# The transposed one-hots of two attention stages compare with a column in PSUM, spread over 512 columns, instead of a scalar operand

## The chip, the cores and the metric

The kernel runs on one core of a Trainium2 chip. The metric is the time of one execution in microseconds (us) on the device. The kernel before takes 9498.83 us as the median of three runs (9497.66 to 9503.5).

## The reference

A graph network over 6250 nodes and 206250 edges sorted by destination. Two mesh convolutions come first; then an attention layer and an edge-aware attention layer (GAT), and these two are where the change lies. For each edge the attention layers need the row of its source node (a gather), the row of its destination node, a softmax over the edges of one destination, and a sum of weighted values per destination:

```python
logits = (q[dst] * k[src]).sum(-1) * scale + (edge_attr @ ew + eb)
pe = jnp.exp(logits - amax[dst])
w = pe / jnp.clip(ssum[dst], 1e-06)
o = jax.ops.segment_sum(w[:, :, None] * v[src], dst, num_segments=n)
...
e = _leaky_relu(e_src[src] + e_dst[dst])
a = _edge_softmax(e, dst, n)
h_neigh = jax.ops.segment_sum(a[:, :, None] * h_src[src], dst, num_segments=n)
h_edge = (X_edge @ W_edge.T).reshape(-1, H, D)
e2 = _leaky_relu(jnp.einsum('ehd,hd->eh', h_edge, attn_edge) + e_dst[dst])
h_edge_agg = jax.ops.segment_sum(_edge_softmax(e2, dst, n)[:, :, None] * h_edge, dst, num_segments=n)
```

## The kernel before, in words

The edges are cut into tiles of 128, quads of four tiles (512 edges) and batches of four quads. There are 101 batches, so 404 quads and 1616 tiles. Since the edges are sorted, the destinations of a tile lie in a window of 128 nodes, and an edge's *place* is its destination's number within that window. `attention_edges` writes out one stage; it is called twice, for the attention stage (tile names that begin with `attn_`) and for the GAT stage (`gat_`). Each engine has its own program, written out in order, and waits on semaphores. In each stage:

- POOL (`gather`, L900) issues one indirect DMA for each tile, which gathers the rows of the tile's 128 source nodes into `gath`. There are 12 quad buffers. Before the first tile of a quad it waits until VectorE has used the quad 12 before (`val_ready`).
- VectorE's `one_hot_T` (L1099) builds for each quad a transposed one-hot `hotT`: partition p, column e is 1 where the place of edge e is p. It compares the places (bf16, in SBUF, the same row in every partition) with the partition's own number.
- TensorE multiplies `hotT` with the window of node rows, which spreads the destination's values over the edges: into `p_q` (L938) in the attention stage, and in the GAT stage into `p_edge` (L921 and L923, in two halves of two tiles each, `score_edges`).
- In the attention stage VectorE multiplies `p_q` with the gathered keys and sums (`score`, L1107 and L1113). In the GAT stage ScalarE copies each half of `p_edge` to `edge` (`keep_edges`, L1010), and VectorE makes the logits of a whole batch from `edge` and `gath` once the last half is copied (`logits`, L1126 to L1131).
- A running maximum (L1145 to L1151), an exponent on ScalarE and two transposes on TensorE make the weights (`weights`, L1159 to L1161). They lie in a PSUM bank, `p_vec`, as does a row of the numbers 0 to 127 (`iota`).
- VectorE's `weigh` builds the one-hot `hot` (L1169) and the weighted values `val` (L1176), in the GAT stage also `val_e` (L1181, named `rows` in the profile, whose memory it borrows). TensorE's `sum_up` multiplies them (L959, L968, L973), and ScalarE adds the sums' columns to the results (`copies`, L1029 and L1032).

The stages are pipelined over batches: while batch b is weighed and summed, batch b+2 is scored. VectorE's order within a step is set by these lines of `step`:

```python
                    if after and k == 0:
                        one_hot_T(after, 0)
                    if after and k + 1 < BQ:
                        one_hot_T(after, k + 1)
                    weigh(b, k)
                    if after and not gat:
                        score(after, k)
```

So at quad 0 of a step two transposed one-hots stand ahead of `weigh`, at quads 1 and 2 one, at quad 3 none. In the GAT stage the step before ends with `logits`. TensorE's order in a GAT step is, for each quad: half 0 of `score_edges` of batch b+2, the sums, half 1, the sums of the edge part, the small sums. ScalarE's is: copy half 0, the `copies` of the quad before (24 and 3 instructions), copy half 1.

Of the kernel before, what the change touches and what calls it, by code (L numbers as in the profile page):

```python
# [7 lines left out]
ALU, ACT, AX = mybir.AluOpType, mybir.ActivationFunctionType, mybir.AxisListType  # L8
# [3 lines left out]
P = 128  # L12
# [15 lines left out]
BQ = TB // QT  # L28
QE, EB = QT * P, TB * P
# [39 lines left out]
def done(eng, sem, n):  # L69

    if not isinstance(n, int) or n > 0:
        eng.wait_ge(sem, n + HEAD)
# [39 lines left out]
def bc(ap, shape):  # L112
    return ap.to_broadcast(shape)
# [639 lines left out]
def attention_edges(nc, gat, w, C, D, acc, first, acc_e, first_e, small, first_small):  # L753
# [8 lines left out]
    LQ = BQ if gat else RB * BQ  # L762
    with Stage(nc, "gat" if gat else "attn") as st:
# [8 lines left out]
        if gat:  # L772
            spare = C["plan"][:, WQ * QE:WQ * QE + LQ * QE // 2].bitcast(BF16)
            places = spare.rearrange("p (q e) -> p q e", e=QE)
        else:
            places = st.sb("places", [P, LQ, QE], BF16)
        hotT = st.sb("hotT", [P, PQ, QE])
# [27 lines left out]
        p_vec = st.ps("p_vec", [P, 512])  # L805
        iota, run_max = p_vec[:, 0:P], p_vec[:, P:2 * P]
        wts = p_vec[:, 2 * P:3 * P].rearrange("p (t s) -> p t s", s=NS)

        early_landed = [st.sem(f"early_landed{c}") for c in range(RB)]
        late_landed = [st.sem(f"late_landed{c}") for c in range(RB)]  # L810
# [5 lines left out]
        iota_made, wts_made = st.sem("iota_made"), st.sem("wts_made")  # L816
# [17 lines left out]
        def _(sp):  # L834
            def early(b):
# [4 lines left out]
                sp.dma_start(starts_in[:, b.c, :], w["n0_b"][:, bass.ds(b.i * TB, TB)]).then_inc(early_landed[b.c], 16)  # L840

            def fetch(b, nxt, _):
                if gat:
                    if nxt:
                        early(nxt)
                    sp.wait_ge(early_landed[b.c], FIRST + b.q * EARLY)
                    _, starts = nc.values_load_multi_w_load_instructions(
                        starts_in[0:1, b.c, :], engines=(SP_ENGINE,), min_val=0, max_val=N,
                        skip_runtime_bounds_check_because="destinations are node numbers")
                else:  # L850
                    starts = starts_of(nc, C, SP_ENGINE, b)

                    done(sp, hotT_ready, (b.i - RB + 1) * BQ)
                    done(sp, scored, (b.i - RB + 1) * BQ)
                    sp.dma_start(places[:, b.c * BQ:(b.c + 1) * BQ, :].rearrange("p q e -> p (q e)"),
                                 places_of(D, b.i * EB, EB)).then_inc(places_landed[b.c], 16)
                    sp.dma_start(*edge_rows(ea[:, b.c, :], w, b)).then_inc(places_landed[b.c], 16)
# [32 lines left out]
        @block.gpsimd  # L890
        def _(pool):
            def gather(b, *_):
                if gat and b.q:
                    pool.wait_ge(early_landed[b.c], FIRST + b.q * EARLY)
                for k in range(BQ):
                    done(pool, val_ready, b.quad(k) - GQ + 1)
                    for t in range(QT):
                        n = k * QT + t
                        rows = idx[:, b.c, n:n + 1] if gat else C["src"][:, b.i * TB + n:b.i * TB + n + 1]
                        pool.indirect_dma_start(  # L900
                            gath[:, b.c * BQ + k, t, :], None, table, bass.IndirectOffsetOnAxis(ap=rows, axis=0))\
                            .then_inc(gath_landed[b.c * BQ + k], 16)
            run_batches(pool, gather)
# [173 lines left out]
        def _(dve):  # L1077
# [8 lines left out]

            nc.vector.memset(sm[:, :, :, :], 0.0).then_inc(sm_cleared, 1)
            nc.vector.tensor_copy(iota, C["iota_row"][:, :]).then_inc(iota_made, 1)
            dve.wait_ge(sm_cleared, 1)
            dve.wait_ge(iota_made, 1)  # L1090

            def one_hot_T(b, k):

                if gat:
                    dve.wait_ge(places_landed[k], (b.i + 1) * 16)
                elif k == 0:
                    dve.wait_ge(places_landed[b.c], (b.q + 1) * 2 * 16)
                done(dve, scored, HS * (b.quad(k) - PQ + 1))
                nc.vector.tensor_scalar(hotT[:, k, :], places[:, (b.c * BQ + k) % LQ, :], C["iota_col"][:, 0:1], None, ALU.is_equal)\  # L1099
                  .then_inc(hotT_ready, 1)  # L1100

            def score(b, k):
# [83 lines left out]
            def step(b, nxt, after):  # L1186
                for k in range(BQ):
# [7 lines that stand above are left out]
                    if nxt and k == 0:  # L1195
                        against_maxima(nxt)
                if nxt:
                    weights(nxt)
                if after:
                    logits(after)  # L1200
            for b in (Batch(0, 0), Batch(0, 1)):
                for k in range(BQ):
                    one_hot_T(b, k)
                    if not gat:
                        score(b, k)
                if b.c == 0:
                    nc.vector.memset(small[:, :], 0.0)
                    nc.vector.memset(first_small[:, :], 0.0)
                elif gat:
                    nc.vector.memset(acc_e[:, :], 0.0)  # L1210
                    nc.vector.memset(first_e[:, :], 0.0).then_inc(cleared, 1)
                logits(b)
                if b.c == 0:
                    nc.vector.memset(first[:, :], 0.0)
                    nc.vector.memset(acc[:, :], 0.0).then_inc(cleared, 1)
                    against_maxima(b)
                    weights(b)
# [619 lines left out]
def build(nc, w, out):  # L1837

    with ExitStack() as ctx:
# [39 lines left out]
        with nc.sbuf_tensor("acc2", [P, NW], F32) as acc, nc.sbuf_tensor("first2", [P, TP], F32) as first, \  # L1879
                nc.sbuf_tensor("small", [SMW, NW], F32) as small, nc.sbuf_tensor("first_small", [SMW, TP], F32) as first_small:  # L1880
            attention_edges(nc, False, w, C, D, acc, first, None, None, small, first_small)
            fold(nc, "fold3", w, C, D["fold3"], first, None, first_small, [0])
            node_stage(nc, "attn", w, C, D, cnt, acc, None, small, out)
            with nc.sbuf_tensor("acc_e", [P, NW], F32) as acc_e, nc.sbuf_tensor("first_e", [P, TP], F32) as first_e:
                attention_edges(nc, True, w, C, D, acc, first, acc_e, first_e, small, first_small)
                fold(nc, "fold4", w, C, D["fold4"], first, first_e, first_small, [1, 2])
                node_stage(nc, "gat", w, C, D, cnt, acc, acc_e, small, out)
# [39 lines left out]
```

## Time and profile before

| | |
|---|---|
| Median of three runs | 9498.83 us (9497.66 to 9503.5) |
| The profiled execution's own time | 9485.96 us |
| Its span | 9484.3 us |
| Busy: PE, DVE, ACT, POOL | 76%, 70%, 44%, 69% of the span |
| First and last gather of the attention stage | 4851.3 and 6888.8 us |
| First and last gather of the GAT stage | 7218.3 and 9255.4 us |

Times in the rows are microseconds from the start of the span, unless marked ns. PE is TensorE's matmul, PEld its weight load, DVE VectorE, ACT ScalarE, POOL GpSimd, SPq the queue from which SyncE issues DMAs. A row names the line of the kernel, the engine, the operation and the tiles (out<-in). What stands behind "<-" in brackets is what ended the idle time before an instruction; "issue" is idle time for which the profile shows no releaser. The duration of an instruction on VectorE is longer than the distance to the next one's start, so both are read below. Shares of busy time are means over stages with different limits; the two attention stages are read by themselves.

### The profile page before, as it was taken

The page shows a single profiled execution, that of the slowest core. Times are in us where ns is not written, and L with a number is a line of the kernel's source. Part 1 is how long each engine was busy: PE and PEld are TensorE (multiplying, and loading weights), DVE is VectorE, ACT ScalarE, POOL GpSimd, SP SyncE. Part 2 cuts the span into 40 slices and gives each one's busy share as a digit, 9 for nine tenths or more (in the row PEclk, how much of TensorE's full clock was granted, in tenths as well). Part 3 has the DMA queues.
Part 4 walks back from the last instruction along what each step waited for, and adds up shares of the span by engine and source line. Part 5 has one row for each costly group of instructions (what it writes and reads, how often), then busy time and mean ns, then how long its engine had stood idle before and what let it go on. Part 6 is the DMA issues. An engine that isn't in the chain of part 4 may idle for free. (4 is left out here: it accounts for less than half of the span.)

```text
span 9484.3 us, 177103 instructions
## 1 busy us (share of the span) xinstructions
PE 7248.4 (76%) x44314; PEld 5824.4 (61%) x44314; DVE 6653.2 (70%) x13926; ACT 4194.0 (44%) x19386; POOL 6545.8 (69%) x6618
## 2 busy tenths in 40 slices
PE   2777777777577777777657777777746999999994
PEld 2555555555455555555546666666635999999993
DVE  5778777777677778878776666666665555555556
ACT  0455555555355555555413333333322555555552
POOL 5777777777377777777537777777704777777770
PEclk7999999999798999999879888898866999999996
DMA  5444444443344444444356666666624666666663
GB/s 138 132 126 126 126 126 126 127 127 108 88 128 126 127 127 128 126 126 126 87 163 193 192 192 190 191 194 192 190 72 107 146 145 145 145 145 146 145 146 90
DMA packets 1667933, 1322.98 MB, mean 139 GB/s; under 512 B 578730, under 2 KB 1444339, under 8 KB 1666782
## 3 DMA queue, kind: packets, MB, share of 16 engines
q1 hardware_dynamic: 1427212, 770.46, 29.6%
q0 software_dynamic: 237088, 539.87, 21.9%
q8 instruction: 360, 5.90, 0.3%
q14 instruction: 663, 5.43, 0.2%
q10 hardware_dynamic: 2610, 1.32, 0.1%
HBM read 1250.67 MB, written 60.09 MB: 138 GB/s over the span
## 5 line engine op out<-in xcount | busy, mean ns | idle before, releaser
L533 POOL DMA_INDIRECT conv_gath<-b,plan x3232 | 3336.0, 1032 | 1148.7 <-issue 979.9
L900 POOL DMA_INDIRECT gat_gath<-g,idx x1616 | 1541.0, 954 | 738.6 <-issue 491.8
L900 POOL DMA_INDIRECT attn_gath<-kv,plan x1616 | 1542.1, 954 | 677.2 <-issue 482.7
L605 ACT ACTIVATE acc<-conv_sums,acc 128x1 f32 x3232 | 847.2, 262 | 1727.3 <-PE conv_sums L567 1359.7
L558 PE MATMUL conv_z<-conv_gath,ident 128*128 128x512 f32 x1616 | 917.1, 651 | 632.5 <-DMA conv_gath<-b,plan 631.3
L567 PEld LDWEIGHTS conv_sums<-conv_hot,conv_m 128*128 128x128 f32 x6464 | 956.2, 224 | 621.2 <-ACT conv_m L614 403.8
L567 PE MATMUL conv_sums<-conv_hot,conv_m 128*128 128x128 f32 x6464 | 1005.1, 313 | 359.8 <-ACT conv_m L614 359.8
L555 PEld LDWEIGHTS conv_z<-conv_win,conv_hotT 128*128 128x128 f32 x6464 | 925.1, 206 | 457.2 <-issue 457.2
L650 DVE TENSOR_REDUCE conv_var<-conv_sq 128x32 f32<-128x512 f32 x808 | 549.6, 680 | 775.1 <-ACT conv_sq L597 775.0
L1029 ACT COPY small<-attn_smalls 40x127 f32 x1616 | 417.6, 258 | 1311.5 <-PE attn_smalls L973 1273.2
L551 PE MATMUL conv_z<-conv_wblock,conv_ea 128*128 128x512 f32 x1616 | 938.8, 666 | 34.2 <-DVE conv_hotT L643 33.3
L555 PE MATMUL conv_z<-conv_win,conv_hotT 128*128 128x128 f32 x6464 | 911.8, 287 | 0.0
L607 ACT COPY acc<-conv_sums 128x127 f32 x3232 | 838.5, 259 | 5.5
L921 PE MATMUL gat_p_edge<-weta,plan 128*128 128x136 f32 x3232 | 729.4, 313 | 34.2 <-DMA plan<-in_xeT 18.5
L959 PE MATMUL attn_sums<-attn_hot,attn_val 128*128 128x128 f32 x3232 | 526.4, 314 | 257.8 <-DVE attn_val L1176 252.9
L1107 DVE TENSOR_TENSOR attn_prod<-attn_p_q,attn_gath 128x512 f32<-128x512 f32 x404 | 279.0, 691 | 619.4 <-DMA attn_gath<-kv,plan 520.6
L1010 ACT COPY gat_edge<-gat_p_edge 128x272 f32<-128x272 f32 x808 | 323.1, 400 | 837.1 <-PE gat_p_edge L923 680.6
L558 PEld LDWEIGHTS conv_z<-conv_gath,ident 128*128 128x128 f32 x1616 | 253.9, 198 | 706.1 <-DMA conv_gath<-b,plan 705.6
L614 ACT ACTIVATE conv_m<-conv_u 128x512 f32<-128x512 f32 x808 | 514.0, 636 | 366.1 <-DVE conv_u L703 231.7
L959 PEld LDWEIGHTS attn_sums<-attn_hot,attn_val 128*128 128x128 f32 x3232 | 460.4, 220 | 312.7 <-DVE attn_val L1176 309.8
L682 DVE TENSOR_TENSOR conv_hot<-iota_row,conv_cols 128x512 f32<-128x512 bf16 x808 | 550.8, 682 | 47.3 <-PE conv_sums L567 47.0
L703 DVE TENSOR_TENSOR conv_u<-conv_u,rows 128x512 f32<-128x512 f32 x808 | 557.6, 690 | 21.0
(361 smaller groups left out, 15443.7 us busy)
## 6 DMA issues: line engine op xcount, KB each, us to landing
conv_win<-a SPq DMA_DIRECT2D x3232, 64.0 KB
conv_places<-places SPq DMA_DIRECT2D x202, 512.0 KB
attn_win<-q SPq DMA_DIRECT2D x1616, 64.0 KB
plan<-in_xeT SPq DMA_DIRECT2D x404, 256.0 KB
conv_gath<-b,plan POOLq DMA_INDIRECT x3232
attn_places<-places SPq DMA_DIRECT2D x101, 512.0 KB
plan<-places SPq DMA_DIRECT2D x404, 128.0 KB
attn_gath<-kv,plan POOLq DMA_INDIRECT x1616
```

Of the source, the lines that this page charges most:

```text
L533: pool.indirect_dma_start(gath[:, b.c * BQ + k, t, :], None, b_table, bass.IndirectOffsetOnAxis(ap=C["src"][:, b.quad(k) * QT + t:b.quad(k ...
L551: nc.tensor.matmul(zb[:, :], ea[:, b.c, :], wblock[:, k * QT:(k + 1) * QT, :].rearrange("p t f -> p (t f)"), start=True, stop=False, skip_ ...
L555: nc.tensor.matmul(zb[:, t * P:(t + 1) * P], hotT[:, s6, t * P:(t + 1) * P], win[:, s12, t, :], start=False, stop=False, skip_group_check= ...
L558: mm = nc.tensor.matmul(zb[:, :], C["ident"][:, :], gath[:, s12, :, :].rearrange("p t f -> p (t f)"), start=False, stop=True, skip_group_c ...
L567: mm = nc.tensor.matmul(sums[so][:, t * P:(t + 1) * P], m[:, k, t * P:(t + 1) * P], hot[:, k, t, :], start=True, stop=True)
L605: act.activation(acc[:, bass.ds(n0, 1)], sums[so][:, t * P:t * P + 1], ACT.Identity, bias=acc[:, bass.ds(n0, 1)]).then_inc(placed, 1)
L607: act.copy(acc[:, bass.ds(n0 + 1, P - 1)], sums[so][:, t * P + 1:(t + 1) * P]).then_inc(placed, 1)
L682: nc.vector.tensor_tensor(hot[:, k, :, :], bc(C["iota_row"][:, :].unsqueeze(1), [P, QT, P]), bc(cols[:, b.i % RC, k * QT:(k + 1) * QT].uns ...
L703: nc.vector.tensor_tensor(ut, ut, bc(beta.unsqueeze(1), [P, QT, P]), ALU.add).then_inc(u_ready, 1)
L900: pool.indirect_dma_start(gath[:, b.c * BQ + k, t, :], None, table, bass.IndirectOffsetOnAxis(ap=rows, axis=0))\
L921: nc.tensor.matmul(et, xeT[:, s4, e], C["weta"][:, :], start=True, stop=False, skip_group_check=True)
L959: mm = nc.tensor.matmul(sums[so][:, t * P:(t + 1) * P], val[:, s2, t, :], hot[:, s2, t, :], start=True, stop=True)
```

## The change

`p_vec` has a free column, and it takes a copy of the partition numbers `iota_col`, made once at the start of each stage. The transposed one-hot is then a comparison of two tensors, the places in SBUF and this column in PSUM with a step of zero over the 512 columns, instead of a comparison of one tensor with a scalar that is read per partition from SBUF. It applies to the two attention stages alone; the two convolutions keep their own `one_hot_T` (L643). No instruction changes its place on any engine, apart from the copy that is added.

```diff
@@ -805,6 +805,7 @@
         p_vec = st.ps("p_vec", [P, 512])
         iota, run_max = p_vec[:, 0:P], p_vec[:, P:2 * P]
         wts = p_vec[:, 2 * P:3 * P].rearrange("p (t s) -> p t s", s=NS)
+        own_node = p_vec[:, 3 * P:3 * P + 1]
 
         early_landed = [st.sem(f"early_landed{c}") for c in range(RB)]
         late_landed = [st.sem(f"late_landed{c}") for c in range(RB)]
@@ -1086,8 +1087,9 @@
 
             nc.vector.memset(sm[:, :, :, :], 0.0).then_inc(sm_cleared, 1)
             nc.vector.tensor_copy(iota, C["iota_row"][:, :]).then_inc(iota_made, 1)
+            nc.vector.tensor_copy(own_node, C["iota_col"][:, :]).then_inc(iota_made, 1)
             dve.wait_ge(sm_cleared, 1)
-            dve.wait_ge(iota_made, 1)
+            dve.wait_ge(iota_made, 2)
 
             def one_hot_T(b, k):
 
@@ -1096,7 +1098,7 @@
                 elif k == 0:
                     dve.wait_ge(places_landed[b.c], (b.q + 1) * 2 * 16)
                 done(dve, scored, HS * (b.quad(k) - PQ + 1))
-                nc.vector.tensor_scalar(hotT[:, k, :], places[:, (b.c * BQ + k) % LQ, :], C["iota_col"][:, 0:1], None, ALU.is_equal)\
+                nc.vector.tensor_tensor(hotT[:, k, :], places[:, (b.c * BQ + k) % LQ, :], bc(own_node, [P, QE]), ALU.is_equal)\
                   .then_inc(hotT_ready, 1)
 
             def score(b, k):
```

## Rows read from the trace of the kernel before

**Rows 1.** Windows of the two stages: busy us of PE, PEld, DVE, ACT, POOL.
```profile
4900.00:6850.00 1950.00, 1449.58 (x9800) 1250.28 (x9801) 1339.70 (x2625) 667.18 (x3962) 1474.64 (x1546) 0.90 0.67 192
7250.00:9250.00 2000.00, 1949.59 (x16015) 1804.14 (x16016) 1115.00 (x2463) 1120.16 (x6743) 1511.99 (x1586) 0.99 0.63 145
```

**Rows 2.** Tile attn_gath: durations min/median/max in ns; idle time before its instructions, times.
```profile
L900 POOL DMA_INDIRECT attn_gath<-kv,plan x1616: 942/946/1211, 4851.3 to 6888.8; - x180
...
  DMA attn_gath<-kv,plan: 520.6, 294
...
  DVE attn_val L1176: 13.7, 31
```

**Rows 3.** Tile gat_gath, the same view.
```profile
L900 POOL DMA_INDIRECT gat_gath<-g,idx x1616: 939/944/1224, 7218.3 to 9255.4; - x180
...
L1126 DVE TENSOR_TENSOR gat_logit<-gat_edge,gat_gath x101: 224/226/227, 7245.5 to 9272.2; 128x64 f32<-128x64 f32 x101
...
  ACT gat_edge L1010: 301.7, 100
...
  DVE gat_val L1176: 5.3, 5
```

**Rows 4.** Groups of POOL: busy us, mean ns | idle before, releasers.
```profile
L900 POOL DMA_INDIRECT attn_gath<-kv,plan x1616 | 1542.1, 954 | 677.2 <-issue 482.7 <-POOLq L173 180.8 <-DVE attn_val L1176 13.7
L900 POOL DMA_INDIRECT gat_gath<-g,idx x1616 | 1541.0, 954 | 738.6 <-issue 491.8 <-POOLq L173 241.4 <-DVE gat_val L1176 5.3
```

**Rows 5.** Groups of DVE by shape, the same columns.
```profile
L1169 DVE TENSOR_TENSOR attn_hot<-attn_p_vec,attn_cols 128x512 f32<-128x512 f32 x404 | 274.7, 680 | 6.6 <-PE attn_smalls L973 6.6
...
L1176 DVE TENSOR_TENSOR gat_val<-gat_gath,gat_p_vec 128x512 f32<-128x512 f32 x404 | 272.9, 675 | 0.0
...
L1099 DVE TENSOR_SCALAR gat_hotT<-plan,iota_col 128x512 f32<-128x512 bf16 x404 | 200.5, 518 | 10.3 <-DMA plan<-places 10.0
L1099 DVE TENSOR_SCALAR attn_hotT<-attn_places,iota_col 128x512 f32<-128x512 bf16 x404 | 196.3, 506 | 3.5 <-DMA attn_ea<-in_ea 3.5
```

**Rows 6.** Timeline of the attention stage: start us, duration us, instruction [idle before].
```profile
5514.00 1.02 POOL L900 DMA_INDIRECT attn_gath<-kv,plan  x1 [0.30 <-issue]
...
5514.42 0.48 DVE L1099 TENSOR_SCALAR attn_hotT<-attn_places,iota_col 128x512 f32<-128x512 bf16 x1
...
5515.32 0.94 POOL L900 DMA_INDIRECT attn_gath<-kv,plan  x1 [0.30 <-issue]
...
5515.41 0.68 DVE L1176 TENSOR_TENSOR attn_val<-attn_gath,attn_p_vec 128x512 f32<-128x512 f32 x1
```

**Rows 7.** Timeline of the GAT stage, from one step to the next.
```profile
8205.02 0.43 ACT L1010 COPY gat_edge<-gat_p_edge 128x272 f32<-128x272 f32 x1
...
8205.40 1.07 PE L973 MATMUL gat_smalls<-gat_hot,gat_sm 128*40 128x128 f32 x8
8205.48 0.23 DVE L1126 TENSOR_TENSOR gat_logit<-gat_edge,gat_gath 128x64 f32<-128x64 f32 x1 [2.89 <-ACT gat_edge L1010]
...
8205.90 0.88 DVE L1099 TENSOR_SCALAR gat_hotT<-plan,iota_col 128x512 f32<-128x512 bf16 x2
...
8206.69 0.68 DVE L1169 TENSOR_TENSOR gat_hot<-gat_p_vec,gat_cols 128x512 f32<-128x512 f32 x1
...
8207.29 0.68 DVE L1176 TENSOR_TENSOR gat_val<-gat_gath,gat_p_vec 128x512 f32<-128x512 f32 x1
...
8208.02 1.16 PE L959 MATMUL gat_sums<-gat_hot,gat_val 128*128 128x128 f32 x8 [0.33 <-DVE gat_val L1176]
```

**Rows 8.** Waits of PE in the GAT stage: total us, times, longest.
```profile
PE gat_sums L959 <- DVE gat_val L1176: 32.5, 97, 0.3
```

**Rows 9.** Timeline of DVE at the start of the attention stage.
```profile
4911.56 0.69 DVE L1107 TENSOR_TENSOR attn_prod<-attn_p_q,attn_gath 128x512 f32<-128x512 f32 x1 [2.25 <-PE attn_p_q L938]
...
4913.38 0.88 DVE L1099 TENSOR_SCALAR attn_hotT<-attn_places,iota_col 128x512 f32<-128x512 bf16 x2
...
4914.78 0.68 DVE L1176 TENSOR_TENSOR attn_val<-attn_gath,attn_p_vec 128x512 f32<-128x512 f32 x1
```

## The prediction

> **What bounds the kernel now.** The change touches one VectorE instruction in two stages, so I read those two stages alone: first the busy times by window, then who waits for the gathers in each stage, then the durations of POOL and VectorE, and last one stretch of each timeline.
>
> By busy time the stages look alike for POOL (1475 of 1950 us and 1512 of 2000) and unlike for TensorE: 74% in the attention stage, 97% in the GAT stage [rows 1]. VectorE is at 69% and 56%; that share alone decides nothing.
>
> In the attention stage POOL issues gather after gather: 1616 instructions between 4851.3 and 6888.8, and only 13.7 us of waiting for VectorE to free a buffer [rows 2]. VectorE in turn stood 520.6 us, 294 times, until a gather landed [rows 2]. So POOL's pace is the pace of the stage: each gather is 0.95 us and 0.30 us of issue [rows 4, 6], and VectorE has about 5 us to spare in each of the 101 batches (520.6 / 101).
>
> In the GAT stage POOL also waits for almost nothing (5.3 us, five times), but there nobody waits for POOL either: VectorE's logits, which need the gathers, are released 100 times by ScalarE's last copy of `edge`, 301.7 us in all [rows 3]. What turns the GAT stage is a chain through four engines, seen where one step ends and the next begins [rows 7]: ScalarE ends its last copy at 8205.45; VectorE starts the logits at 8205.48, the two transposed one-hots at 8205.90, `hot` at 8206.69, `val` at 8207.29 (end 8207.97); TensorE starts its sums at 8208.02, after 0.33 us without work. That wait is there in 97 batches [rows 8]. From these sums on TensorE is busy until the next step's end, so whatever comes later here makes the whole batch later. The batch takes (9272.2 - 7245.5) / 100 = 20.3 us with the start-up in it [rows 3].
>
> **The change part by part.** *The instruction.* 404 compares per stage, now 506 and 518 ns in the mean, become comparisons of a tensor in SBUF with one in PSUM. The nearest rows are `val`, which has just this pair of operands (675 ns), and `hot`, which spreads a column over 128 (680 ns) [rows 5]. What counts in VectorE's queue is the distance of starts: the two old compares take 8206.69 - 8205.90 = 0.79 us, 0.395 each, while `hot` takes 8207.29 - 8206.69 = 0.60 [rows 7]. So each compare costs 0.205 us more. The bounds: nothing, if it ran as the old one, and about 0.30 if it were a tenth of a microsecond slower than `hot`; I take 0.205, since the operand pair is that of `val`.
>
> The Trainium skill (VectorE: DVE Perf Modes, the section on the TRN2 errata) gives a tensor-by-tensor operation on fp32 (N + 151) / 0.96 ns, which is 691 ns here. The rows with an operand in PSUM are 11 to 16 ns shorter; by the page's figure the GAT term below would be about 3 us larger (198 compares of 16 ns).
>
> *GAT stage, the chain.* Two compares stand between the logits and `val` in each of the 99 steps that have a batch b+2. Nothing covers them, as TensorE already waits for `val` [rows 8]: 2 x 0.205 = 0.41 us for each step, 99 x 0.41 = 40.6 us. I round down to 0.40, since the mean of the old compare (518 ns) says that some are longer than the two here: **+39.6 us**. TensorE's score of quad 0 waits for the first of the two, but its delay of 0.2 us ends before `val` does. The compares at quads 1 and 2 (0.205 us each) are covered: VectorE has 301.7 us of idle time ahead of the logits alone [rows 3], 3 us per batch, and that cover is spent nowhere else.
>
> *Attention stage, POOL.* A gather that meets an old compare is stretched: 1.02 us at 5514.00 with the compare at 5514.42, and 0.94 us at 5515.32 with `val` beside it [rows 6]. The median is 946 ns and the mean 954 [rows 2, 4]. If the new compare leaves POOL alone as `val` does, the stage loses 1542.1 - 1616 x 0.946 = **-13.4 us**. The bounds: nothing, and 1542.1 - 1616 x 0.942 = 19.8 us, by the shortest gather.
>
> The Trainium skill (SBUF — State Buffer, Who interferes with whom) says of an access to the port pair that VectorE and GpSimd share that the loser is blocked for the other's whole instruction. That the old compares disturb gathers is what rows 6 show; but blocked for 0.48 us in each of 404 quads would be 194 us, and the rows allow 19.8. The measurement decides, and the sum goes by it.
>
> VectorE's 404 x 0.205 = 83 us more in this stage lie in its 520.6 us of waiting for gathers, which shrink accordingly. Only before the pipeline is full do they count: the first `val` waits for VectorE's own way through batches 0 and 1 (compare, TensorE, product, eight times, then the two compares of 4913.38) [rows 9], and POOL waits for that `val`. Ten compares at 0.2 us, less a little stretch that goes: **+1.8 us**.
>
> *GAT stage, POOL.* The same 1541.0 - 1616 x 0.944 = 15.5 us leave POOL there too, but they are worth nothing, since nobody waits for it. POOL will instead run into the buffers' limit and wait for `val`.
>
> *Small parts.* The added copy of one column stands before VectorE's wait for the first places and is hidden by it. The GAT stage's start-up: +0.2 us for the first compare.
>
> *Sum:* 39.6 - 13.4 + 1.8 + 0.2 = +28 us. On the profiled execution (9485.96, its span 9484.3) that is 9514; that execution is 12.9 us below the median of the runs, 9498.83, and against this median the forecast is **9527 us**, 0.3% slower.
>
> **The rivals.**
> 1. *The new compare disturbs POOL as the old one did.* It still reads the places from SBUF and writes to SBUF. Then the 13.4 us stay: +42, 9541 us. Against it: the gather beside `val` is undisturbed [rows 6].
> 2. *The GAT stage swallows the delay.* TensorE's wait is only 0.33 us of 20.3; if its 97% were slack by other waits, the 0.41 us would be taken up: -11.6 us, 9487 us, no change that can be told. Against it: 97 waits in 101 batches.
> 3. *The other side: POOL paces the GAT stage too.* For it: POOL issues without a pause there, from 7218.3 to 9255.4, as long as the attention stage's gathers last. If the logits really waited for the last gather, and ScalarE's copy only happened to end last, both stages would give back POOL's stretch: -13.4 + 1.8 - 15.5 = -27 us, 9472 us, faster by 0.28%. It decides from the point where the gather of batch b+2 lands later than its last copy; the copy ends 0.03 us ahead of the logits [rows 7], so I hold it unlikely.
> 4. *Spreading one PSUM column over 512 costs something of its own.* At a tenth of a microsecond more per compare, 2 x 0.1 x 99 = 20 us on top: +48, 9547 us. No row has a step of zero over so many columns; `hot` spreads over 128 and pays nothing.
>
> **How the numbers follow.** The forecast has a chance of 0.67, with its own range 9515 to 9537 (the compare's distance of starts between 0.57 and 0.62 us, the gain on POOL between 10 and 19.8, and the spread of the runs). Rival 1: 0.10, rival 2: 0.10, rival 3: 0.07, rival 4: 0.06. A measurement of this kernel tells about 0.2%, 19 us, from no change: faster than 9479.8 is rival 3, 0.07; the same is rival 2 and the low end of the forecast, 0.20; slower than 9517.8 is the rest, 0.73. The range of 8 in 10 leaves out rivals 2 and 3 and goes from 9503 to 9550.
>
> **What would show it.** The compares at 675 to 685 ns in both stages. Gathers at a mean of 944 to 947 ns, with a maximum no longer above 1.2 us. In the GAT stage TensorE's wait for `val` at 0.7 us per batch instead of 0.33, about 70 us in all, the logits 20.5 us apart, and POOL waiting some 40 to 50 us for `val`. In the attention stage VectorE's wait for gathers below 450 us, and the last gather 10 to 13 us earlier after the first. The prediction is wrong if the GAT stage keeps its length, or if the gathers stay at 954 ns.

## The result and the profile after

The changed kernel takes 9523.98 us in the median of 12 runs (9521.94 to 9529.89); the kernel before, run beside it, 9498.44 (9492.18 to 9509.89). The ratio is 1.0027 with a 95% interval from 1.0018 to 1.0036: 25.5 us slower, between 17 and 34. The forecast was 9527 us and +28.

The profiled executions are 38.1 us apart (spans 9522.4 and 9484.3), more than the medians, because the one of before is below all 12 of its timed runs. Of the 38.1 us, 5.1 arise ahead of the two stages, in code that is the same in both: the attention stage's first gather starts at 4856.4 instead of 4851.3. The two stages account for nearly all of the rest, and they are read one by one. Line numbers from L901 on are one or two higher than before.

The changed instruction first: the groups of VectorE by shape in the profile after (busy us, mean ns | idle before, releasers). The old compares of [rows 5] had means of 518 and 506 ns.

```profile
L1101 DVE TENSOR_TENSOR gat_hotT<-plan,gat_p_vec 128x512 f32<-128x512 bf16 x404 | 266.1, 680 | 10.0 <-DMA plan<-places 9.7 <-issue 0.2
L1101 DVE TENSOR_TENSOR attn_hotT<-attn_places,attn_p_vec 128x512 f32<-128x512 bf16 x404 | 266.1, 679 | 3.6 <-DMA attn_ea<-in_ea 3.6
```

680 and 679 ns is what `val` and `hot` take. A column spread over 512 costs no more than one over 128 (`hot`, 680 ns).

The GAT stage after, tile gat_gath (durations min/median/max in ns, then idle time before the tile's instructions), which answers to [rows 3]:

```profile
L901 POOL DMA_INDIRECT gat_gath<-g,idx x1616: 942/947/994, 7216.4 to 9292.3; - x180
...
L1128 DVE TENSOR_TENSOR gat_logit<-gat_edge,gat_gath x101: 224/226/226, 7243.7 to 9310.9; 128x64 f32<-128x64 f32 x101
...
  DVE gat_val L1178: 68.6, 84
```

From the first logits to the last it is 2067.2 us, where it was 9272.2 - 7245.5 = 2026.7: +40.5 us. POOL is undisturbed (the longest gather 994 ns instead of 1224) and has no use of it: it now waits for VectorE's `val` 84 times, 68.6 us. The same place in the timeline as [rows 7], after:

```profile
8201.16 0.43 ACT L1011 COPY gat_edge<-gat_p_edge 128x272 f32<-128x272 f32 x1
...
8201.62 0.23 DVE L1128 TENSOR_TENSOR gat_logit<-gat_edge,gat_gath 128x64 f32<-128x64 f32 x1 [2.91 <-ACT gat_edge L1011]
...
8202.03 1.28 DVE L1101 TENSOR_TENSOR gat_hotT<-plan,gat_p_vec 128x512 f32<-128x512 bf16 x2
...
8202.81 0.47 PE L922 MATMUL gat_p_edge<-weta,plan 128*128 128x136 f32 x2 [0.22 <-issue]
...
8203.23 0.68 DVE L1171 TENSOR_TENSOR gat_hot<-gat_p_vec,gat_cols 128x512 f32<-128x512 f32 x1
...
8203.83 0.68 DVE L1178 TENSOR_TENSOR gat_val<-gat_gath,gat_p_vec 128x512 f32<-128x512 f32 x1
...
8204.56 1.16 PE L960 MATMUL gat_sums<-gat_hot,gat_val 128*128 128x128 f32 x8 [0.54 <-DVE gat_val L1178]
```

The two compares take 8203.23 - 8202.03 = 1.20 us from start to start instead of 0.79, and from the logits to TensorE's sums it is 8204.56 - 8201.62 = 2.94 us instead of 2.54. TensorE's extra idle time comes in two pieces, ahead of the score of quad 0 and ahead of the sums. In total, from TensorE's waits in the GAT stage (us, times, longest), against 32.5 us for `val` in [rows 8]:

```profile
PE gat_sums L960 <- DVE gat_val L1178: 51.2, 95, 0.5
PE gat_p_edge L922 <- issue: 27.0, 96, 1.4
```

The score of quad 0 waits in the program for the first compare's `hotT`, though the profile names no releaser for it. This wait was there before too, but shorter and in fewer batches:

```profile
PE gat_p_edge L921 <- issue: 5.9, 25, 1.2
```

The attention stage after, tile attn_gath, which answers to [rows 2]:

```profile
L901 POOL DMA_INDIRECT attn_gath<-kv,plan x1616: 945/949/963, 4856.4 to 6886.8; - x180
...
  DMA attn_gath<-kv,plan: 447.4, 284
```

and the groups of POOL, which answer to [rows 4]:

```profile
L901 POOL DMA_INDIRECT gat_gath<-g,idx x1616 | 1528.6, 946 | 789.7 <-issue 479.6 <-POOLq L173 241.5 <-DVE gat_val L1178 68.6
L901 POOL DMA_INDIRECT attn_gath<-kv,plan x1616 | 1532.5, 948 | 678.7 <-issue 487.1 <-POOLq L173 179.9 <-DVE attn_val L1178 11.8
```

From the first gather to the last the stage takes 2030.4 us instead of 2037.5: -7.1. The longest gather is 963 ns, where it was 1211. Most of VectorE's 83 us more have gone into its waiting for gathers, 447.4 us instead of 520.6. What POOL pays at the start is in its waits: the longest wait for `val` is 6.4 us, where it was 4.3. Its waits after, and before:

```profile
POOL attn_gath L901 <- DVE attn_val L1178: 11.8, 18, 6.4
```

```profile
POOL attn_gath L900 <- DVE attn_val L1176: 13.7, 31, 4.3
```

### The profile page after: what moved, and what is told of

It reads as the page before. It is cut to its first block and busy times, and to the rows that moved or that the text cites. A ratio compares the mean times of both kernels' runs of the same rounds, so it can differ in the third digit from the quotient of the medians.

```text
span 9522.4 us, 177105 instructions
## 1 busy us (share of the span) xinstructions
PE 7244.0 (76%) x44314; PEld 5815.5 (61%) x44314; DVE 6793.9 (71%) x13928; ACT 4203.2 (44%) x19386; POOL 6527.0 (69%) x6618
## 5 line engine op out<-in xcount | busy, mean ns | idle before, releaser
L901 POOL DMA_INDIRECT gat_gath<-g,idx x1616 | 1528.6, 946 | 789.7 <-issue 479.6
L901 POOL DMA_INDIRECT attn_gath<-kv,plan x1616 | 1532.5, 948 | 678.7 <-issue 487.1
L922 PE MATMUL gat_p_edge<-weta,plan 128*128 128x136 f32 x3232 | 729.0, 313 | 55.0 <-issue 27.6
L1109 DVE TENSOR_TENSOR attn_prod<-attn_p_q,attn_gath 128x512 f32<-128x512 f32 x404 | 279.1, 691 | 541.7 <-DMA attn_gath<-kv,plan 447.4
```

Source lines behind the costliest of these rows:

```text
L901: pool.indirect_dma_start(gath[:, b.c * BQ + k, t, :], None, table, bass.IndirectOffsetOnAxis(ap=rows, axis=0))\
L922: nc.tensor.matmul(et, xeT[:, s4, e], C["weta"][:, :], start=True, stop=False, skip_group_check=True)
```

## The experiments

My theory had two parts that the result adds up: the attention stage goes at POOL's pace and gains what POOL gains; the GAT stage turns on the chain logits, two compares, `hot`, `val`, sums, and loses what the two compares lose. The rivals were that another compare or another engine paces the GAT stage, and that POOL's gain comes from something else than the operand's place. All times of one job are compared with the kernel before on the same chip, which took 9481.22 us in the first four experiments and 9486.77 in the last four. The times expected were worked out from 9498.83 us, so it is the distance from the kernel before that is to be compared, not the time itself. Below, a stage's length is first to last gather in the attention stage (2037.5 us before) and first to last logits in the GAT stage (2026.7).

### One stage at a time

```diff
-                nc.vector.tensor_tensor(... bc(own_node, [P, QE]), ALU.is_equal)
+                if not gat:            # second experiment: if gat
+                    nc.vector.tensor_tensor(... bc(own_node, [P, QE]), ALU.is_equal)
+                else:
+                    nc.vector.tensor_scalar(... C["iota_col"][:, 0:1], None, ALU.is_equal)
```

> The new compare in the attention stage alone; the GAT stage keeps the old one. Theory (the attention stage goes at POOL's pace, and the new compare frees POOL): gathers of the attention stage at a mean of 945 to 949 ns, those of the GAT stage still at 954; the time from the attention stage's first gather to its last falls by 7 to 12 us; 9487 to 9492 us, the GAT logits 20.08 us apart as before. Rival (VectorE's 83 us more in that stage are not hidden): longer by up to that, 9500 to 9580 us.

> The new compare in the GAT stage alone. Theory (two compares stand on the chain from ScalarE's last copy over VectorE to TensorE, 0.41 us per batch): the logits 20.50 us apart instead of 20.08, the stage 40 us longer, 9534 to 9540 us, with POOL's gathers there at 946 ns and no use in it. Rival (the GAT stage goes at POOL's pace and only the attention stage or the start lost the time): no longer than before.

Measured: the attention stage alone 9474.33 us, ratio 0.9991 (0.9982 to 1.0000); the GAT stage alone 9521.15 us, ratio 1.0043 (1.0029 to 1.0057). Tile attn_gath and the group of POOL of the first, then gat_logit in the first and in the second:

```profile
L901 POOL DMA_INDIRECT attn_gath<-kv,plan x1616: 941/947/964, 4848.5 to 6875.2; - x180
...
L901 POOL DMA_INDIRECT attn_gath<-kv,plan x1616 | 1528.8, 946 | 678.2 <-issue 486.2 <-POOLq L173 179.5 <-DVE attn_val L1182 12.6
```

```profile
L1132 DVE TENSOR_TENSOR gat_logit<-gat_edge,gat_gath x101: 224/225/227, 7232.7 to 9259.7; 128x64 f32<-128x64 f32 x101
```

```profile
L1132 DVE TENSOR_TENSOR gat_logit<-gat_edge,gat_gath x101: 224/225/226, 7240.4 to 9308.1; 128x64 f32<-128x64 f32 x101
```

Alone, the attention stage is 2026.7 us, 10.8 shorter, and the GAT stage there is as before (2027.0). Alone, the GAT stage is 2067.7 us, 41.0 longer. The two parts have opposite signs, and neither stage's length changes with the other's compare. The timed -7 us of the first has an interval that reaches from -17 to 0, so its gain is told by the stage's length more than by the time. The timed sum, -7 and +40, agrees with the +25.5 of both within the intervals.

### The two compares ahead of the logits

```diff
                 for k in range(BQ):
-                    if after and k == 0:
+                    if after and k == 0 and (not gat or b.i == 0):
                         one_hot_T(after, 0)
-                    if after and k + 1 < BQ:
+                    if after and k + 1 < BQ and (not gat or k or b.i == 0):
                         one_hot_T(after, k + 1)
...
                 if nxt:
                     weights(nxt)
+                if gat and after and after.i + 1 < NBATCH:
+                    one_hot_T(after.next(), 0)
+                    one_hot_T(after.next(), 1)
                 if after:
                     logits(after)
```

The order of the GAT stage on VectorE changes so that the compares of the next step's quads 0 and 1 run while VectorE waits for ScalarE's last copy: once with the new compare, once with the old.

> The changed kernel, and in the GAT stage the two compares of quads 0 and 1 are issued one place earlier, ahead of the logits, while VectorE waits for ScalarE's last copy; no compare stands on the chain any more. Theory: TensorE no longer waits for val, its own work is about 20.08 - 0.34 = 19.75 us per batch, so POOL becomes the pace of this stage too, undisturbed: 16 x (0.946 + 0.305) = 20.0 us per batch. GAT stage 10 to 13 us shorter than before, attention stage 7 to 12: 9475 to 9482 us, 45 us below the changed kernel. Rival (the chain is not what turns the stage, or the compares ahead of the logits delay them): as the changed kernel, 9524.

> The kernel before, with the same two compares of the GAT stage issued ahead of the logits. Theory: TensorE's wait goes, but POOL, stretched by the old compare to 954 ns, paces the stage at 16 x (0.954 + 0.305) = 20.14 us per batch, about its mean before: 9493 to 9502 us, no change that can be told. Rival (POOL does not pace the stage once the chain is shorter): TensorE's 19.75 us per batch, 35 us less, 9460 to 9465 us; the third kernel would then be 10 us below that.

Measured: 9443.11 us with the new compare, ratio 0.9960 (0.9946 to 0.9973), and 9464.32 with the old, ratio 0.9984 (0.9975 to 0.9993). The first beats both kernels, by 38 us the one before. Its timeline of VectorE:

```profile
8208.34 1.27 DVE L1101 TENSOR_TENSOR gat_hotT<-plan,gat_p_vec 128x512 f32<-128x512 bf16 x2
8211.66 0.23 DVE L1128 TENSOR_TENSOR gat_logit<-gat_edge,gat_gath 128x64 f32<-128x64 f32 x1 [2.05 <-DMA gat_gath<-g,idx]
```

and tile gat_gath, of the one with the new compare:

```profile
L901 POOL DMA_INDIRECT gat_gath<-g,idx x1616: 940/945/1007, 7205.7 to 9227.7; - x180
...
L1128 DVE TENSOR_TENSOR gat_logit<-gat_edge,gat_gath x101: 224/225/301, 7233.3 to 9232.9; 128x64 f32<-128x64 f32 x101
...
  ACT gat_edge L1011: 117.7, 58
  DMA gat_gath<-g,idx: 109.3, 43
  DVE gat_val L1178: 21.2, 56
```

and of the one with the old:

```profile
L900 POOL DMA_INDIRECT gat_gath<-g,idx x1616: 940/944/1223, 7222.4 to 9255.6; - x180
...
L1126 DVE TENSOR_TENSOR gat_logit<-gat_edge,gat_gath x101: 224/225/250, 7249.8 to 9260.7; 128x64 f32<-128x64 f32 x101
...
  DMA gat_gath<-g,idx: 171.9, 57
  ACT gat_edge L1010: 102.8, 44
  DVE gat_val L1176: 16.8, 49
```

In both, the logits now wait for a landing gather, in 43 and 57 of the 101 batches, which did not happen before, and POOL itself waits for `val` only 21.2 and 16.8 us in all. With the chain shorter, POOL paces the stage, as the theory said, and then an undisturbed POOL is worth something there too. With the new compare the gathers take 2022.0 us from first to last, with the old 2033.2; before it was 2037.1.

The size was expected wrongly. I had the first at 9475 to 9482 us, 17 to 24 below before, and the second without a change; they are 38 and 17 us below their own "before". The 9464 us of the second lie among the times of its rival, but the rival was 35 us below before, and by it the logits would not wait for gathers. The pace of POOL was right; what I left out is the stage's end. Before, the last logits came 9272.2 - 9255.4 = 16.8 us after POOL's last gather began, since the chain ran about that far behind POOL from the first batches on. Now they come 5.2 and 5.1 us after it. These 11.6 and 11.7 us are gained once, beside the pace: 15.1 + 11.6 = 26.7 us for the new compare and 3.9 + 11.7 = 15.6 for the old.

### What frees POOL

In the third pair, one kernel keeps the tensor-by-tensor compare but takes the column from SBUF, and one keeps the compare with a scalar but reads the scalar from PSUM.

```diff
-  nc.vector.tensor_tensor(hotT[...], places[...], bc(own_node, [P, QE]), ALU.is_equal)
+  nc.vector.tensor_tensor(hotT[...], places[...], bc(C["iota_col"][:, 0:1], [P, QE]), ALU.is_equal)
```

```diff
-  nc.vector.tensor_tensor(hotT[...], places[...], bc(own_node, [P, QE]), ALU.is_equal)
+  nc.vector.tensor_scalar(hotT[...], places[...], own_node, None, ALU.is_equal)
```

> The changed kernel, but the column of the comparison stays in SBUF: a tensor-by-tensor compare with both operands in SBUF, in both stages. The distance of starts should stay 0.60 us, so the GAT chain costs the same 41 us. Theory (it is the place of the second operand that frees POOL): the gathers are disturbed, at 954 ns or more in the mean, up to the 1032 of the convolutions, where VectorE has several such operations per quad; the attention stage gains nothing or loses up to 1616 x 0.078 = 126 us; 40 to 160 us above the kernel before. Rival (any tensor-by-tensor compare frees POOL): gathers at 946 ns, time as the changed kernel, 0.3% above before.

> The changed kernel, but with the old kind of instruction: a compare with a scalar per partition, the scalar read from the PSUM column. Theory (what disturbs POOL is the faster way in which the scalar compare runs, at 480 ns instead of 680, whatever the scalar's place): compares at 480 to 520 ns, gathers at 954, time within 5 us of the kernel before. Rival (an operand in PSUM alone slows the compare and frees POOL): compares at 680, gathers at 946, time as the changed kernel.

Measured: the column in SBUF 9554.43 us, ratio 1.0073 (1.0060 to 1.0087); the scalar in PSUM 9487.78 us, ratio 1.0000 (0.9991 to 1.0009). The groups of POOL and one of VectorE with the column in SBUF:

```profile
L901 POOL DMA_INDIRECT gat_gath<-g,idx x1616 | 1580.5, 978 | 738.7 <-issue 492.3 <-POOLq L173 241.5 <-DVE gat_val L1178 5.0
L901 POOL DMA_INDIRECT attn_gath<-kv,plan x1616 | 1569.2, 971 | 678.8 <-issue 485.8 <-POOLq L173 181.9 <-DVE attn_val L1178 11.1
...
L1101 DVE TENSOR_TENSOR attn_hotT<-attn_places,iota_col 128x512 f32<-128x512 bf16 x404 | 268.8, 685 | 3.7 <-DMA attn_ea<-in_ea 3.7
```

and with the scalar in PSUM:

```profile
L901 POOL DMA_INDIRECT attn_gath<-kv,plan x1616 | 1544.9, 956 | 676.9 <-issue 483.1 <-POOLq L173 180.5 <-DVE attn_val L1178 13.4
...
L1101 DVE TENSOR_SCALAR attn_hotT<-attn_places,attn_p_vec 128x512 f32<-128x512 bf16 x404 | 201.5, 519 | 3.8 <-DMA attn_ea<-in_ea 3.8
```

A tensor-by-tensor compare with both operands in SBUF disturbs the gathers more than the old one did: 971 and 978 ns instead of 954, and the attention stage is 27.6 us longer than before (first gather 4845.4, last 6910.5). So the kind of instruction alone does not free POOL. Nor does PSUM alone: the scalar in PSUM leaves the compare about as fast as it was (519 ns) and the gathers as slow (956). Of the four combinations of scalar or tensor with SBUF or PSUM, only the second tensor in PSUM frees POOL. The Trainium skill (SBUF — State Buffer, Who interferes with whom) says that a VectorE instruction with at most one SBUF input and outside its two-port modes doesn't contend with GpSimd, while one with two SBUF inputs contends with GpSimd's reads. The gathers agree: 946 to 948 ns in the changed kernel, 971 with the column in SBUF.

The column in SBUF also tells something of the GAT stage. Its logits there, and the gathers of the GAT stage alone with the new compare:

```profile
L1128 DVE TENSOR_TENSOR gat_logit<-gat_edge,gat_gath x101: 224/226/227, 7267.4 to 9334.0; 128x64 f32<-128x64 f32 x101
```

```profile
L901 POOL DMA_INDIRECT gat_gath<-g,idx x1616 | 1526.0, 944 | 792.6 <-issue 479.2 <-POOLq L173 241.3 <-DVE gat_val L1182 72.2
```

With gathers of 978 ns the stage takes 2066.6 us, with gathers of 944 ns 2067.7. The slower gathers only fill the time in which POOL otherwise waits for `val` (5.0 us instead of 72.2), so POOL does not pace the stage in this order of VectorE.

### Which compares of the GAT stage count

```diff
+                if not gat or k > 1:      # the second: not gat or k == 0
                     nc.vector.tensor_tensor(... bc(own_node, [P, QE]), ALU.is_equal)
+                else:
+                    nc.vector.tensor_scalar(... C["iota_col"][:, 0:1], None, ALU.is_equal)
```

> The new compare everywhere but at quads 0 and 1 of the GAT stage, whose two compares stand between the logits and val and keep the old form. Theory (only those two are on the chain): the GAT logits 20.08 us apart as before, the attention stage 11 us shorter: 8 to 13 us below the kernel before. Rival (every compare of the GAT stage costs its 0.2 us): 404 - 202 = 202 compares x 0.205 = 41 us minus 11, 30 us above.

> The new compare in the attention stage and at quad 0 of the GAT stage alone, one of the two on the chain. Theory: GAT logits 20.08 + 0.205 = 20.29 us apart, the stage 20 us longer, the attention stage 11 us shorter: 9 us above the kernel before (5 to 14). Rival (the chain has slack for one compare or more): 11 us below before; rival (the chain counts more than starts, such as TensorE's own wait for the first compare): more than 14 us above.

Measured: with quads 0 and 1 in the old form 9473.01 us, ratio 0.9985 (0.9976 to 0.9994); with quad 0 alone in the new form 9494.85 us, ratio 1.0007 (0.9997 to 1.0016). That is 14 us below their before and 8 us above it, where 8 to 13 below and 9 above were expected. Tile gat_logit of the one and of the other:

```profile
L1132 DVE TENSOR_TENSOR gat_logit<-gat_edge,gat_gath x101: 224/226/226, 7240.0 to 9268.7; 128x64 f32<-128x64 f32 x101
```

```profile
L1132 DVE TENSOR_TENSOR gat_logit<-gat_edge,gat_gath x101: 224/226/261, 7236.7 to 9286.6; 128x64 f32<-128x64 f32 x101
```

Half of the GAT stage's compares in the new form, but off the chain: 2028.7 us, 2 more than before. One on the chain: 2049.9, 23.2 more. Two on it: 2067.7, 41.0 more. The cost goes by the compares between the logits and `val`, about 20 us for each; the others cost 2 us at most. TensorE's waits with one on the chain:

```profile
PE gat_p_edge L922 <- issue: 25.0, 97, 0.4
PE gat_sums L960 <- DVE gat_val L1182: 19.6, 49, 0.5
PE gat_sums L960 <- issue: 16.1, 48, 0.3
```

The compare of quad 0 shows up ahead of the score of quad 0 alone: 25.0 us, where it was 5.9, while the two waits ahead of the sums are 35.7 us together, little more than the 32.5 before. By difference, the rest of the 51.2 us in the changed kernel goes with the compare of quad 1; no run has that one alone.

## Why the prediction came out as it did

- **The instruction.** Put at 675 to 685 ns and a distance of 0.60 us; it is 679 and 680 ns and 0.60. The two bounds (as fast as the old one, or a tenth slower than `hot`) were not reached. The 691 ns by the Trainium skill (VectorE: DVE Perf Modes, the section on the TRN2 errata) did not come either. An operand in PSUM does not always make such an operation shorter than that, as rows 5 suggested: `attn_prod`, which reads `p_q` from PSUM, has a mean of 691 ns in the profile before.
- **The GAT chain.** Put at +39.6 us (and 0.2 for the start); the stage is 40.5 us longer in the changed kernel and 41.0 alone, so the 40.6 us before rounding down were nearer. That it is these two compares and their number is shown by none, one and two of them on the chain: 2, 23 and 41 us.
- **TensorE's wait.** Here the working missed a part: I put all of the new idle time, 0.7 us per batch or 70 us, into the wait for `val`. That wait is 51.2 us; another 27.0 stand ahead of the score of quad 0, which waits for the first compare. What is new in them is 18.7 and 21.1 us, 39.8 together, nearly what the stage grew by, so the missed part did not touch the time.
- **POOL in the attention stage.** Put at -13.4 us for the gathers and +1.8 for the start. Alone, the stage is 10.8 shorter, against -11.6 forecast. In the profile of the changed kernel it is only 7.1: the gathers are even (945 to 963 ns), but their median is 949 ns and not 946, and their busy time of 1532.5 us is 9.6 below before's, where alone it is 1528.8, 13.3 below. Four later profiles of the same code in this stage have a median of 946 or 947, so this is the execution and not the change; why that execution's gathers are 3 ns longer stays open. The start cost 6.4 - 4.3 = 2.1 us.
- **POOL in the GAT stage.** Worth nothing, as forecast; its wait for `val` was put at 40 to 50 us and is 68.6. Such a wait takes in the 0.30 us that the issue needs anyway, which I had not counted: POOL's idle time by `issue` and `val` together grows from 497.1 to 548.2 us, by 51.1.
- **The rivals.** That the new compare disturbs POOL is refuted by the longest gather (963 instead of 1211 ns). That the GAT stage swallows the delay is refuted by the same experiment as above. That POOL paces the GAT stage is false for both kernels and true once the chain is shorter: only then do the logits wait for gathers, and gathers of 978 instead of 944 ns left the stage as long as it was. A cost of the 512-fold spread does not show: 679 and 680 ns.

The result, +25.5 us, is within 3 us of the forecast's +28, and part of that closeness is luck. By the profiles the two stages are -7.1 + 40.5 = 33.4 us longer, 5 more than forecast: the gain in the attention stage was 4.5 us smaller in that execution, and the GAT stage cost 0.7 us more. The timed medians err the other way, and the median of before moved between jobs from 9481 to 9498 us, two thirds of the effect. The interval of the result, 17 to 34 us, holds all three figures.

## What to carry to other kernels

Before making an instruction longer in order to relieve another engine, ask in each stage which engine paces it: here the relief was worth 11 us where POOL did, nothing where a chain through VectorE did, and there the longer instruction cost its full 0.2 us each time it stood on that chain. The same instruction is free if the order puts it where its engine waits anyway; moved ahead of the logits, the change goes from 0.27% slower to 0.4% faster. That is 38 us below the kernel before, and the new order alone, with the old compare, gives 17 of them. When a stage changes from one pace to another, count its end as well: a chain that ran 17 us behind the gathers gave 12 us back there.

## What the runs showed of the hardware that I had not expected

Two operands in SBUF disturb the gathers more than the fast compare with a scalar does: the longest gather is 1471 ns against 1211, and the mean 971 against 954. And a scalar read from PSUM hardly slows the fast compare: 519 and 520 ns in the two stages, with 506 and 518 from SBUF. The longest gather with the column in SBUF, from tile attn_gath of that kernel:

```profile
L901 POOL DMA_INDIRECT attn_gath<-kv,plan x1616: 942/946/1471, 4845.4 to 6910.5; - x180
```
